# A gated graph cell on a TensorE-bound kernel: four direct groups for five, and another order in the passage to the gathered groups

### What does this kernel compute?

```python
hidden = emb[items]                                           # 2048 x 50 x 128
input_in = A[:, :, :n] @ (hidden @ w_in.T + b_in) + b_iah
input_out = A[:, :, n:] @ (hidden @ w_out.T + b_out) + b_oah
inputs = concatenate([input_in, input_out], axis=2)
gi, gh = inputs @ w_ih.T + b_ih, hidden @ w_hh.T + b_hh       # split in r, i, n
resetgate, inputgate = sigmoid(i_r + h_r), sigmoid(i_i + h_i)
newgate = tanh(i_n + resetgate * h_n)
return newgate + inputgate * (hidden - newgate)
```

### What does the change do?

- There are four direct groups and eight stage slots, for five and seven, so 53 entries for 54.
- The last entry leaves the loop. Its two `linear` calls stand around `aggregate(0, 0)`, and on VectorE its two additions stand around the x_low part of group 0. The last store comes after the first seed on ScalarE.
- Each PSUM pair is written by a `mark_pair` of its own as soon as the addition that reads it last is done. `pair_of` turns the numbering so that group 0 takes the pair that comes free first.
- In the first steps the gates of groups 2 and 3 precede the aggregation of groups 4 and 5, which are the first two gathered ones.

```diff
-STAGE_SLOTS = 7
+STAGE_SLOTS = 8
-DIRECT, DIRECT_AT, DIRECT_STEP = 5, 13, 7
+DIRECT, DIRECT_AT, DIRECT_STEP = 4, 13, 7
+PAIR_AT = 2 * ENTRIES % PAIRS
...
+        def pair_of(s):
+            return gate_ps[(PAIR_AT + s) % PAIRS]
...
-            for i in range(1, ENTRIES):
-                if i + 1 < ENTRIES:
-                    transpose_emb(i + 1)
+            for i in range(1, ENTRIES - 1):
+                transpose_emb(i + 1)
                 for n in range(2):
                     linear(i, n)
-            def mark_banks():
-                pe.wait_ge(row_ready, 2 * ENTRIES)
-                pe.wait_ge(w_high_ready, 2)
-                pe.wait_ge(w_low_ready, 2)
-                for pair in gate_ps:
-                    for q in range(2):
-                        last = nc.tensor.matmul(pair[:, q * BANK:q * BANK + GATES * HIDDEN], w_high[:, 0, 0:128],
-                                                w_high[:, 0, :], start=True, stop=True)
-                last.then_inc(banks_marked, 1)
+            def mark_pair(p):
+                pe.wait_ge(row_ready, 2 * ENTRIES - PAIRS + p + 1)
+                if p == 0:
+                    pe.wait_ge(w_high_ready, 2)
+                    pe.wait_ge(w_low_ready, 2)
+                for q in range(2):
+                    last = nc.tensor.matmul(pair_of(p)[:, q * BANK:q * BANK + GATES * HIDDEN], w_high[:, 0, 0:128],
+                                            w_high[:, 0, :], start=True, stop=True)
+                last.then_inc(pairs_marked, 1)
...
             pe.wait_ge(row_ready, 2 * (DIRECT_AT + (DIRECT - 1) * DIRECT_STEP + 1))
+            linear(ENTRIES - 1, 0)
+            mark_pair(0)
             aggregate(0, 0)
+            linear(ENTRIES - 1, 1)
             aggregate(0, 1)
-            mark_banks()
+            mark_pair(1)
             def step(r, s):
                 ahead = later(r, s, 2)
-                if is_first(r) and s == 0:
-                    gates(r, s)
-                    aggregate(*ahead)
+                if is_first(r) and s < DIRECT:
+                    if s == 0:
+                        gates(r, s)
+                        aggregate(*ahead)
+                        mark_pair(2)
+                    elif s < DIRECT - 2:
+                        aggregate(*ahead)
+                        gates(r, s)
+                    else:
+                        gates(r, s)
+                        if s == DIRECT - 1:
+                            aggregate(r, DIRECT)
+                            aggregate(r, DIRECT + 1)
                     return
...
             store_rows(TABLE_TILES - 2)
-            store_rows(TABLE_TILES - 1)
...
             def seed(r, s):
-                pair = gate_ps[s % PAIRS]
+                pair = pair_of(s)
+                if is_first(r) and s < PAIRS:
+                    act.wait_ge(pairs_marked, s + 1)
...
             x_high_part(0, 0)
+            seed(0, 0)
+            store_rows(TABLE_TILES - 1)
             x_high_part(0, 1)
-            act.wait_ge(banks_marked, 1)
-            seed(0, 0)
             seed(0, 1)
...
-            for i in range(ENTRIES):
+            for i in range(ENTRIES - 1):
...
             dve.wait_ge(zeroed, 2)
+            wait_for_slot(ENTRIES - 1)
             for s in range(2):
+                row_of(ENTRIES - 1, s)
                 x_low_part(0, s)
```

More of the change, by code:

```diff
@@ L163, in build @@
         w_low_ready = sem("w_low_ready")
-        banks_marked = sem("banks_marked")
+        pairs_marked = sem("pairs_marked")
         zeroed = sem("zeroed")
@@ L420, in gates @@
                 pe.wait_ge(seeded, g + 1)
-                pair, x_slot = gate_ps[s % PAIRS], s % X_SLOTS
+                pair, x_slot = pair_of(s), s % X_SLOTS
                 for q in range(2):
@@ L510, in sigmoids @@
                     act.wait_ge(result_ready, r * (BODY // 2) + (s - TAIL_SLOTS) // 2 + 1)
-                nc.scalar.activation(rz[0:HALF, s % TAIL_SLOTS, :, :], halves(gate_ps[s % PAIRS], 0, 2 * HIDDEN),
+                nc.scalar.activation(rz[0:HALF, s % TAIL_SLOTS, :, :], halves(pair_of(s), 0, 2 * HIDDEN),
                                      ACT.Sigmoid).then_inc(rz_ready, 1)
@@ L594, in split_weights, with wait_for_slot @@
                                             ALU.subtract).then_inc(w_low_ready, 1)
-            for i in range(ENTRIES):
+            def wait_for_slot(i):
                 t = tile_at(i)
+                if direct_at(i) is None and t >= STAGE_SLOTS:
+                    dve.wait_ge(row_stored[t % STAGE_SLOTS], 16 * (t // STAGE_SLOTS))
+            for i in range(ENTRIES - 1):
                 if i == SPLIT_AT + 6:
                     split_weights()
-                if direct_at(i) is None and t >= STAGE_SLOTS:
-                    dve.wait_ge(row_stored[t % STAGE_SLOTS], 16 * (t // STAGE_SLOTS))
+                wait_for_slot(i)
                 for n in range(2):
@@ L629, in argument @@
                 nc.vector.tensor_tensor(new[0:HALF, at, :, :],
-                                        halves(gate_ps[s % PAIRS], 2 * HIDDEN, 3 * HIDDEN),
+                                        halves(pair_of(s), 2 * HIDDEN, 3 * HIDDEN),
                                         new[0:HALF, at, :, :], ALU.add).then_inc(new_arg_ready, 1)
```

### What does the profiler show before the change?

How to read it: one execution, slowest core, us unless ns; L and a number is a source line. 1 busy time by engine, 2 the same in 40 slices (tenths; PEclk the granted TensorE clock), 3 DMA queues, 4 the chain that set the end, 5 groups by cost and what they waited for, 6 DMA issues and landing times.

```text
span 1408.2 us, 29715 instructions
## 1 busy us (share of the span) xinstructions
PE 1395.0 (99%) x8982; PEld 1391.8 (99%) x8982; DVE 1122.8 (80%) x2020; ACT 1008.6 (72%) x2158; POOL 856.2 (61%) x864
## 2 busy tenths in 40 slices
PE   8999999999999999999999999999999999999998
PEld 8999999999999999999999999999999999999998
DVE  7996887877878778778778777787787787777877
ACT  3335777777777777777777777777777777777776
POOL 4003776666666666666666666666666666666660
PEclk9999999999999999999999999999999999999999
DMA  9998999999999999999999999999999999999993
GB/s 357 417 415 313 372 379 348 338 338 329 335 340 332 337 334 335 340 322 337 343 328 341 335 337 337 333 330 336 338 331 339 334 338 325 333 343 328 337 338 112
DMA packets 163431, 472.96 MB, mean 336 GB/s; under 512 B 30864, under 2 KB 75472, under 8 KB 163392
## 3 DMA queue, kind: packets, MB, share of 16 engines
q0 software_dynamic: 65232, 319.66, 66.0%
q1 hardware_dynamic: 90400, 113.03, 24.6%
q10 hardware_dynamic: 7760, 39.78, 6.9%
HBM read 380.08 MB, written 92.27 MB: 335 GB/s over the span
## 4 chain that ended last, share of the span: by engine, by line
PE 97%; DMA 1%; DVE 1%; issue 0%; POOL 0%; ACTq 0%; ACT 0%; POOLq 0%; DVEq 0%
PE gate_ps L426 60%; PE agg_ps L409 29%; PE gate_ps L360 7%; PE agg_ps L347 1%; DMA bias_tab<-b_tab 1%; DMA rows<-table,near_index 0%; DMA table<-rows 0%; DVE rows L585 0%; POOL rows L316 0%; DVE diff L644 0%; DVE result L650 0%; DVE new L625 0%; DVE diff L637 0%; ACT rz L511 0%; DVE bias_gate L558 0%
## 5 line engine op out<-in xcount | busy, mean ns | idle before, releaser
L316 POOL DMA_INDIRECT rows<-table,near_index x810 | 832.3, 1028 | 481.9 <-issue 200.6
L426 PE MATMUL gate_ps<-w_high,x_high 128*125 128x384 f32 x1640 | 594.4, 362 | 1.1 <-ACT gate_ps L501 1.1
L426 PE MATMUL gate_ps<-w_high,x_low 128*125 128x384 f32 x1640 | 553.8, 338 | 0.0
L426 PE MATMUL gate_ps<-w_low,x_high 128*125 128x384 f32 x1640 | 551.7, 336 | 0.0
L409 PE MATMUL agg_ps<-adj,rows 125*128 125x150 f32 x3280 | 485.7, 290 | 1.6 <-DMA rows<-table,near_index 1.3
L409 PEld LDWEIGHTS agg_ps<-adj,rows 125*128 125x128 f32 x3280 | 463.4, 189 | 2.6 <-DMA rows<-table,near_index 1.9
L493 ACT ACTIVATE x_high<-agg_ps 128x500 fp32r<-128x500 f32 x410 | 243.9, 595 | 167.1 <-PE agg_ps L409 164.2
L511 ACT ACTIVATE rz<-gate_ps 125x512 f32<-125x512 f32 x410 | 244.9, 597 | 145.2 <-PE gate_ps L426 144.9
L625 DVE TENSOR_TENSOR new<-rz,rows 125x256 f32<-125x256 f32 x410 | 174.4, 425 | 190.7 <-ACT rz L511 180.4
L617 DVE TENSOR_TENSOR x_low<-agg_ps,x_high 128x500 fp32r<-128x500 f32 x410 | 278.9, 680 | 48.8 <-ACT x_high L493 8.4
L426 PEld LDWEIGHTS gate_ps<-w_high,x_high 128*125 128x125 f32 x1640 | 304.7, 186 | 1.4 <-DVE x_low L617 1.4
(11 more groups left out here) (42 smaller groups left out, 399.7 us busy)
## 6 DMA issues: line engine op xcount, KB each, us to landing
out<-result SPq DMA_DIRECT2D x205, 256.0 KB
adj<-adjacency SPq DMA_DIRECT2D x548, 75.0 KB
table<-rows ACTq DMA_DIRECT2D x49, 768.0 KB, 8.7
rows<-table,near_index POOLq DMA_INDIRECT x810, 6.0
adj<-adjacency SPq DMA_DIRECT2D x274, 37.5 KB
emb_rows<-emb SPq DMA_DIRECT2D x24, 256.0 KB, 7.4
item<-items POOLq DMA_DIRECT2D x1, 396.0 KB, 7.0
w_all<-w_ih ACTq DMA_DIRECT2D x1, 384.0 KB, 4.6
```

Of the source, the lines that this page charges most:

```text
L316: pool.indirect_dma_start(out=rows[:, slot, q, :], out_offset=None, in_=table, in_offset=bass.IndirectOffsetOnAxis(ap=near_index[:, part, ...
L426: last = nc.tensor.matmul(pair[0:HALF, q * BANK:q * BANK + GATES * HIDDEN], x[:, x_slot, 2 * n + q, 0:HALF], w[:, n, :], start=False, stop ...
```

### How long did it take before?

| what | before |
|---|---|
| time, median of 3 runs | 1411.15 us (1410.24 to 1411.51) |
| the profiled execution | 1410.37 us, span 1408.2 us |
| PE busy in the span | 1395.0 us (99%) |
| DVE, ACT, POOL busy | 80%, 72%, 61% |
| granted TensorE clock | 0.998 |
| PE waits in the trace: for the seed of the first gates, for gathered rows, others | 1.1 us, 1.3 us (2 times), 4.2 us |
| DMA instructions of the gathers: first of all on the table | starts at 124.42 us |
| one group on PE, in the chain: aggregation x8, gates x12 | 1.02 us, 2.10 us |
| x_high on ACT (L493), x_low on DVE (L617), a table addition on DVE (L585) | 0.595, 0.680, 0.822 us |

### Faster or slower?

Change in run time: +0.26%.

The changed kernel takes 1414.18 us (median of 8 runs, 1413.37 to 1416.96), the kernel before 1410.11 us beside it (8 runs). The ratio is 1.0026, with a 95% interval of 1.0018 to 1.0035: it is slower by 0.26%, about 4 us.

What follows compares the result with a forecast made beforehand. TensorE, busy for 99% of the span, was taken as the bound; 3 us saved, returned as waits for gathered rows, put the gates of group 4 0.4 us later, at 138.8 us: 1411.5 us, range 1409.2 to 1414.0.

Steps and rivals of the forecast that it cites:

- the work that the change frees: TensorE before the gathers: one entry (1.98 us) and 1.09 us before the first gates go; it runs dry near 128.4 us.
- the 3 us saved: TensorE time before the gates of group 4, expected to come back as waits for gathered rows, ending 0.4 us later.
- the shorter queue for the last store: End of the table phase: stores before it leave 2 us sooner, so it lands 1 to 1.5 us before 123.5 us.
- the third gathered group: Gathers before the gates of group 4: its landing, estimated at 136.9 us, comes at 135.7 when shifted by 1.2 us.
- The strongest way to the other side: Store lands no sooner, gathers collide with adjacency loads: 2 to 3 us slower, 1414 us; slower by over 0.2% had 0.12.

Runs made afterwards that it cites:

- a sixth: The changed kernel with added products that compute nothing, 14 before the aggregation of group 4 and 13 before that of group 5: 1412.99 us, ratio 1.0017.

### Why was the prediction not right?

The forecast was no change, 1411.5 us with a range up to 1414.0, and a chance of 0.82 for within 0.2%. The measured median is 1414.18 us, 0.2 us above the range, and the kernel is slower by 0.26% (interval 0.18 to 0.35). As a difference the miss is larger: the forecast added 0.4 us to the 1411.15 us of the kernel before, and the change cost about 4 us beside 1410.11 us.

**The main cause.** The change takes one of five direct groups away while the gathers that must take its place come no sooner. So TensorE runs dry at 128.7 us and waits 5.1 us for gathered rows, 1.3 before, and what follows runs 1.5 us longer at half the clock. In the table phase the DMA engines are as full as TensorE, 410 to 423 GB/s at a busy share near 1.00, and the last table store lands when the last of these engines has moved its part of the bytes. It landed at 123.5 to 123.7 us in five kernels that issued it between 115.8 and 119.7 us. In a sixth, whose DMA engines had moved 0.5 MB less by 20 us, it was issued at 119.43 and landed at 124.87 us. The entry taken from TensorE made the stores queue longer (a median of 7.6 us to land, 6.0 before) and brought nothing forward. With 0.77 MB of other loads left out of that phase the store landed 1.5 us sooner and the kernel took 1.5 us less, 1412.66 us; with 0.98 MB more it landed 2.3 us later, and the kernel took 1422.17 us, 8 us more than the changed one, of which the later landing explains only 2.1. With the count alone changed in the kernel before, it took 1414.45 us, the full loss; with five direct groups and all the rest of the change, 1410.09 us, none of it.

**Right: the work that the change frees.** That the first gates would start near 117.6 us and TensorE run dry near 128.4 us held: the first gates started at 117.80 us without a wait, and it was dry at 128.7. That all three of the first gathered groups had to land before the gates of group 4, and that the 3 us saved would come back as waits for gathered rows, was the right mechanism. They did come back, as 5.1 us of such waits.

**Wrong: the shorter queue for the last store.** The prediction let the last store land 1 to 1.5 us sooner than 123.5 us, because the stores before it had left 2 us sooner. It landed at 123.50 us, against 123.51 before. This is the step that failed. The issue time had been worked out well (117.6, measured 117.87), and on most engines the queue was in fact shorter: between 117.50 and 118.50 us the DMA share was 0.37, against 0.96 before. But a landing waits for the last engine, and one engine worked on alone until 123.01 us. The rows before pointed to full DMA engines, with a DMA share of 0.99 and 410 GB/s from 90 to 105 us and 5.92 us for the last store; they did not show how far behind the last engine was. After the result I blamed the place of the last addition. That too was wrong: with the last table tile finished first, the store was issued at 115.96 us and landed at 123.66.

**Mis-sized: the third gathered group.** I estimated 136.9 us, which is 12.5 us after the first gather; it took 13.2 (124.32 to 137.5 us).

**Missing: the clock.** The sum took all products after the waits at full speed. After two idle stretches of 2.58 and 2.35 us the granted clock was 0.50, 1.2 GHz for 2.4, and the aggregation of group 6 and the gates of group 4 behind it took 2.37 and 2.55 us. With the two stretches filled by products that nobody reads, the clock stayed at 1.00 there, and the gates of group 4 came 1.6 us sooner after the first gather; the kernel took 1412.99 us. So waiting had a price beyond its length. TensorE's busy time shows it on the profile's page: 1395.8 us after, 1395.0 before, with fewer instructions.

The miss adds up. The predicted end of the gates of group 4 was 138.8 us and the measured one 142.46, 3.7 us later: 1.1 for the first gather, which started at 124.32 us and not 1.2 us sooner than before, and 0.7 for the third group, which together are the 1.8 us between 135.7 and 137.5. The other 1.8 are in the aggregation and the gates behind it, 4.92 us for 3.12: 1.5 are the low clock, and 0.3 are left at the upper level too, where an aggregation after a wait took 1.29 us and not 1.02. The strongest way to the other side, that the store lands no sooner and the gathers collide with the adjacency loads, for 1414 us, had the right time and the right first half; the second half isn't shown, since the first two gathered groups landed as long after the first gather as before (7.0 and 10.6 us, against 6.9 and 10.8).

### What carries over to other kernels?

Before a preparatory stage is shortened on the engine that looks like its bound, read the DMA share of the same stretch: where both are full, taking away the engine's work may bring nothing forward and only uncover the transfers. Then look at the end of the stretch too, since a transfer lands with the last of its DMA engines and not with the mean. Work that is there to cover a latency is to be counted against when the latency ends, and a store's issue time says little of its landing while one of the engines still has earlier bytes to move. And a wait of some microseconds on TensorE is to be priced with the slow products after it, here 1.5 us on top of 5.

### What did the runs show of the hardware?

- The time at which the last of a series of stores landed was the same to 0.2 us in five kernels with issues 3.9 us apart; the time from issue to landing took up the difference (7.66, 7.70, 5.92, 5.63 and 3.87 us, in the order of issue). In a sixth execution, 0.5 MB behind since the first 20 us, it landed at 124.87 us, 5.44 us after its issue.
- The bulk of the engines ended before the last one: the DMA share was 0.06 with 25 GB/s from 121.5 to 123.0 us in the changed kernel, and from 122.5 to 125.0 us with 0.98 MB more. The last stores landed 0.5 and 0.8 us after the end of these stretches.
- The bytes of the whole series moved that landing: 0.77 MB fewer brought it 1.5 us forward, 0.98 MB more put it 2.3 us back, beside the 1.8 and 2.3 us that they take at 420 GB/s. The Trainium skill, "DMA: Bandwidth & Descriptors", section "Where 436 GB/s comes from", gives 435 GB/s as the ceiling of the path to SBUF. The 423 GB/s from 90 to 105 us in the changed kernel are just below it.
- TensorE's granted clock fell to 0.50 after waits of 2.58 and 2.35 us with one aggregation of 1.29 us between them, after a single wait of 5.45 us, and with 0.77 MB of loads left out after waits of 0.65 and 2.35 us with an aggregation between them. Waits of 0.76 and 0.54 us with gates between them, and single waits of 1.34 and 1.40 us, left it at 1.00.
